# Attention on one core: the maximum over the scores, taken whole or in two halves of eight heads

## The chip, the cores and the metric

The kernel runs on one core of a Trainium2 chip. It is one program of 16000 instructions for a residual stack of eight stages. The metric is the device time of one execution in microseconds (us). The core has five engines that run beside each other and wait for each other through semaphores: TensorE (PE in the rows, PEld for its weight loads) for matrix products, VectorE (DVE), ScalarE (ACT), GpSimd (POOL), and SyncE (SP), which here only issues transfers. Products land in PSUM, eight banks of 512 floats for each of 128 partitions; the rest lies in SBUF.

## The reference

The input x is 16 sequences of 128 tokens with 128 features. Four pairs of blocks are added to it in turn, each on a layer norm of x: a windowed attention and a routed expert block (stage 0), then three cross attentions, each followed by another feed-forward block. The change sits in the three cross attentions, which the reference writes alike:

```python
qh = (q @ Wq.T + bq).reshape(B, L, H, E)          # B=16, L=128, H=16 heads, E=8
kh = (k @ Wk.T + bk).reshape(B, S, H, E)          # S=77 context tokens
scores = jnp.einsum('blhe,bshe->bhls', qh, kh)
scores = scores * tau[:, None, None, :] + delta[:, None, None, :]
a = jax.nn.softmax(scale * scores, axis=-1)
out = jnp.einsum('bhls,bshd->blhd', a, vh).reshape(B, L, D)
return out @ Wo.T + bo
...
x = x + _L1_xcond_ref(_layernorm(x, axis=-1), ctx_1024, ctx_1024, condB_tau[:, None], ...)
```

For one sequence the scores are 128 rows (tokens) of 16 heads times 77 context tokens, 1232 numbers a row. The softmax needs the maximum over each 77 of them.

## The kernel before

The function `attention` is called three times (L = 1, 2, 3). It treats one of the 16 sequences, a *tile* n, per step t of a loop that is written out for t = -5 to 20, and each engine has its own written order of the work in a step. The tiles are staged: TensorE, ScalarE, GpSimd and VectorE work on different tiles in the same step.

What happens to tile n, with the names that the rows show:

- TensorE turns the normalised rows and makes the queries (L1003, L1006), then the scores: L1025, eight product instructions into banks 0 to 3, four heads in each, and L1028, which adds delta to them. The scores have one buffer (`b_scores`), so the scores of tile n wait until both subtractions of tile n-1 are done: `after(pe, shifted, 2 * n)`.
- VectorE takes the maximum of all 16 heads in one reduce (L864, 1232 numbers to 16), and subtracts it in two halves of eight heads (L870, 616 numbers each), from PSUM into `exps`, a ring of EB = 4 buffers. Each half adds one to the semaphore `shifted`.
- ScalarE takes the exponential of each half in place (L935). VectorE sums it (L877) and inverts the sum (L878), one step later. GpSimd multiplies (L820).
- Three steps later TensorE transposes the 16 heads of `exps` in four groups of four (L955, function `turn`), each of which adds one to `pT_psum`; ScalarE copies each group out of PSUM (L898), and TensorE multiplies it with the values (L962, `weigh`). The output product follows (L1011 to L1013).

Two orders matter around the change. On TensorE a step runs: groups 0 and 1 of tile t-3, the front work, the scores of tile t+1, then groups 2 and 3 of tile t-3. Groups 2 and 3 of a tile m so come right behind the scores of tile m+4. On VectorE a step runs: maximum and subtractions of tile t, sum of tile t-1, and in the steps t = -5, -1, 3 and 7 the moments (L259, L262) of four tiles that the layer norm needs.

Because `exps` is a ring of four, the subtraction of tile n overwrites tile n-4. VectorE therefore waits until all four groups of tile n-4 are transposed:

```python
after(dve, pT_psum, 4 * (n - EB + 1))
```

`after` leaves out a wait for zero or less, so tiles 0 to 3 have none. `order.link(instruction)` adds a semaphore to a VectorE instruction and makes VectorE wait for it, so that the next instruction reads finished data. After the attention the feed-forward stage begins while its last tiles still run (`following`).

Of the kernel before, what the change touches and what calls it, by code (L numbers as in the profile page):

```python
# [18 lines left out]
ALU = mybir.AluOpType  # L19
AX = mybir.AxisListType.X  # L20
# [67 lines left out]
def after(engine, semaphore, value):  # L88

    if not isinstance(value, int) or value > 0:  # L90
        engine.wait_ge(semaphore, value)
# [13 lines left out]
def valid(n):  # L105
    return not isinstance(n, int) or 0 <= n < NB


def spread(ap, axis, n):

    shape = list(ap.shape)
    return ap.unsqueeze(axis).broadcast_to(shape[:axis] + [n] + shape[axis:])
# [627 lines left out]
def attention(nc, r, L, ffn, blanks=None):  # L740

    with ExitStack() as ctx:
# [6 lines left out]
        def sem(name):  # L749
            return signal(ctx, nc.semaphore(f"at{L}_" + name))  # L750
# [49 lines left out]
        with nc.Block() as block:  # L800
            @block.sync
            def _(sp):
                if blanks is not None:
                    blank_rows(sp, r, blanks, blanked)
                following.sync(sp)
# [41 lines left out]
            @block.vector  # L847
            def _(dve):
                v = nc.vector
                order = Chain(nc.vector, order_s, sem("settled"))  # L850

                def moments(i):

                    after(dve, xn_ready, 4 * (i - 1))
                    norm.take_moments(order, i % 2, [r.x[:, n, :] for n in range(i * G, i * G + G)])

                for t in STEPS:
                    n = t
                    if valid(n):

                        dve.wait_ge(scores_psum, n + 1)
                        scores = b_scores[:, :, SC].rearrange("p g (j s) -> p g j s", s=S)
                        mx4 = mx[:, :].rearrange("p (g j) -> p g j", g=4)
                        order.link(v.tensor_reduce(mx4, scores, AX, ALU.max))  # L864

                        after(dve, pT_psum, 4 * (n - EB + 1))
                        e = exps[n % EB][:, :, :].rearrange("p (g j) s -> p g j s", g=4)
                        for h in range(2):
                            two = slice(2 * h, 2 * h + 2)
                            v.tensor_tensor(e[:, two], scores[:, two], spread(mx4[:, two], 3, S), ALU.subtract).then_inc(shifted, 1)  # L870
                    n = t - 1
                    if valid(n):

                        dve.wait_ge(exps_ready, 2 * n + 2)
                        after(dve, probs_ready, n - 1)
                        after(dve, rtotal_ready, n)
                        order.link(v.tensor_reduce(total[:, :], exps[n % EB][:, :, :], AX, ALU.add))  # L877
                        v.reciprocal(rtotal[n % 2][:, :], total[:, :]).then_inc(rtotal_ready, 1)  # L878
                    n = t + 5
                    if valid(n) and n % G == 0:  # L880
                        moments(n // G)
                    if t == FIRST:

                        for k, (n0, n1) in enumerate(K_PARTS):
                            dve.wait_ge(k_psum, k + 1)
                            v.tensor_copy(kT[:, n0:n1, :], r.bank[k][:, 0:(n1 - n0) * S].rearrange("p (n s) -> p n s", s=S))
                        dve.wait_ge(k_psum, 4)
                        v.tensor_tensor(tau_bq[:, :], b_tau_bq, r.tau[:, :], ALU.mult).then_inc(kT_ready, 1)
                following.vector(dve)
# [1213 lines left out]
```

## Time and profile before

| | |
|---|---|
| Median of 3 runs (lowest to highest) | 753.27 us (752.17 to 754.34) |
| The profiled execution's own time | 751.88 us |
| Its span, first to last instruction | 750.2 us |
| TensorE busy | 547.3 us (73%) |
| VectorE busy | 496.7 us (66%) |
| GpSimd busy | 416.2 us (55%) |
| ScalarE busy | 357.7 us (48%) |
| VectorE L864, maximum, 48 times | 68.7 us |
| VectorE L870, subtraction, 96 times | 72.3 us |
| VectorE L877, sum, 48 times | 68.5 us |
| Granted TensorE clock, mean | 0.864 |

The three attentions lie at about 150 to 255 us, 300 to 400 us and 565 to 670 us. A row of the timeline gives the start in the span, how long the instruction (or a merged run of them, x2 or x8) took, its engine, line and shapes, and in brackets how long the engine sat idle before it and what the profile names as the releaser. Matmul ends are modelled. The releaser is inferred: where several semaphores are waited for, it is the one whose work ended last.

### The profile page before, as it was taken

To read this page: it belongs to the slowest core of one execution; us is meant where nothing else is said; L and a number is where in the kernel's file an instruction comes from. 1 tells how busy PE (TensorE), PEld (TensorE's weight loads), DVE (VectorE), ACT (ScalarE), POOL (GpSimd) and SP (SyncE) were. 2 spreads that over 40 slices of the span, in tenths; PEclk is the share of its full clock that TensorE was granted. 3 is DMA by queue.
4 is the path that set the end of the run, shared out by engine and by line. 5 is a ranking of instruction groups with operands and counts; after the bars stand their busy time and mean duration, and the time that the engine had idled before them with its cause. 6 is when DMAs were issued, how large, how long until landed. Compare 5 with 4: busy or idle time off the path is not lost. (4 is left out here: it accounts for less than half of the span.)

```text
span 750.2 us, 16000 instructions
## 1 busy us (share of the span) xinstructions
PE 547.3 (73%) x5295; PEld 448.4 (60%) x5296; DVE 496.7 (66%) x1306; ACT 357.7 (48%) x909; POOL 416.2 (55%) x516
## 2 busy tenths in 40 slices
PE   2774998777999724779998202999746899983596
PEld 1664998745777513457777102888634577763595
DVE  4967566669888684599886650555456988866132
ACT  2250665346788400367885000555314678850363
POOL 4804233258875575578753673466605877547144
PEclk9995899988999955889999555999969799995699
DMA  4088000099960000897000111222130000012231
GB/s 143 14 261 256 1 1 0 0 140 151 149 106 2 1 1 0 172 204 133 2 2 2 37 53 53 68 76 72 36 113 0 1 3 15 16 31 98 72 96 42
DMA packets 58023, 49.22 MB, mean 66 GB/s; under 512 B 5256, under 2 KB 52046, under 8 KB 57947
## 3 DMA queue, kind: packets, MB, share of 16 engines
q1 hardware_dynamic: 53262, 39.81, 26.3%
q0 software_dynamic: 3872, 7.40, 2.9%
q10 hardware_dynamic: 816, 1.07, 0.5%
q8 instruction: 42, 0.69, 0.4%
q14 instruction: 31, 0.25, 0.1%
HBM read 20.19 MB, written 28.13 MB: 64 GB/s over the span
## 5 line engine op out<-in xcount | busy, mean ns | idle before, releaser
L820 POOL TENSOR_TENSOR at_exps<-at_exps,at_rtotal 128x1232 f32<-128x1232 f32 x48 | 108.0, 2250 | 67.2 <-DVE at_rtotal L878 66.9
L898 ACT ACTIVATE at_pT<-banks 77x512 f32<-77x512 f32 x192 | 103.7, 590 | 29.7 <-PE banks L955 29.7
L955 PE MATMUL banks<-ident,at_exps 128*77 128x128 f32 x768 | 107.3, 284 | 6.7 <-ACT at_pT L898 4.2
L955 PEld LDWEIGHTS banks<-ident,at_exps 128*77 128x77 f32 x768 | 86.9, 151 | 33.2 <-issue 25.5
L864 DVE TENSOR_REDUCE at_mx<-banks 128x16 f32<-128x1232 f32 x48 | 68.7, 1432 | 27.5 <-PE banks L1028 27.2
L870 DVE TENSOR_TENSOR at_exps<-banks,at_mx 128x616 f32<-128x616 f32 x96 | 72.3, 795 | 1.6
L877 DVE TENSOR_REDUCE at_total<-at_exps 128x16 f32<-128x1232 f32 x48 | 68.5, 1426 | 2.6 <-ACT at_exps L935 2.6
L1532 POOL DMA_INDIRECT gf_y_rows<-gf_y,gf_target x46 | 45.4, 987 | 41.2 <-DVE gf_y L1649 29.9
L935 ACT ACTIVATE at_exps<-at_exps 128x616 f32<-128x616 f32 x96 | 64.3, 718 | 4.7 <-DVE at_exps L870 4.7
L962 PE MATMUL banks<-at_pT,at_v_wide 77*32 77x128 f32 x1536 | 62.5, 280 | 0.1
L1025 PE MATMUL banks<-at_k_wide,at_qT 32*128 32x308 f32 x384 | 40.9, 496 | 23.1 <-DVE at_exps L870 13.2
L962 PEld LDWEIGHTS banks<-at_pT,at_v_wide 77*32 77x32 f32 x1536 | 36.4, 109 | 16.0 <-issue 15.7
L366 POOL DMA_INDIRECT gf_scratch<-gf_sort_rows,gf_sort_pos_i x32 | 31.2, 976 | 21.8 <-DVE gf_sort_pos_i L360 12.7
L1259 ACT ACTIVATE rf_hidden<-banks,rf_b 128x128 f32<-128x128 f32 x128 | 34.9, 382 | 12.1 <-PE banks L1305 12.0
L843 POOL TENSOR_SCALAR at_xn<-x_res,at_norm_moments,at_norm_rstd 128x128 f32<-128x128 f32 x48 | 38.1, 795 | 1.3
L825 POOL TENSOR_TENSOR at_k_wide<-at_kT,mask 128x308 f32<-128x308 f32 x48 | 33.7, 702 | 7.1 <-PE banks L1028 5.1
L917 ACT ACTIVATE at_xnT<-banks 128x128 f32<-128x128 f32 x48 | 13.2, 274 | 50.5 <-PE banks L1003 29.8
L267 POOL TENSOR_TENSOR rf_norm_var_eps<-rf_norm_moments,eps 128x1 f32<-128x1 f32 (+1 forms) x20 | 4.0, 200 | 58.8 <-DVE rf_norm_moments L262 58.8
L1879 POOL DMA_INDIRECT out<-sf_total,sf_target x19 | 18.8, 989 | 31.1 <-DVE sf_total L1959 29.6
L1305 PE MATMUL banks<-rf_xnT,rf_w 128*128 128x128 f32 x256 | 34.3, 291 | 0.4 <-issue 0.4
L1025 PEld LDWEIGHTS banks<-at_k_wide,at_qT 32*128 32x128 f32 x384 | 16.2, 193 | 29.6 <-ACT at_qT L923 14.2
L1313 PE MATMUL banks<-raw_L_W,rf_hidden 128*128 x256 | 33.8, 282 | 0.0
(394 smaller groups left out, 1345.8 us busy)
## 6 DMA issues: line engine op xcount, KB each, us to landing
gf_scratch<-blank SPq DMA_DIRECT2D x19, 520.0 KB, 13.7
sf_scratch<-blank SPq DMA_DIRECT2D x9, 1028.0 KB, 21.7
gf_rows<-gf_scratch SPq DMA_DIRECT2D x23, 130.0 KB, 2.2
sf_rows<-sf_scratch SPq DMA_DIRECT2D x19, 128.5 KB, 2.1
raw_L_W<-in_L_ffn_W SPq DMA_DIRECT2D x1, 2048.0 KB, 10.8
L_W<-in_L_ffn_W SPq DMA_DIRECT2D x2, 1024.0 KB, 7.0
at_exps<-gf_y_rows SPq DMA_DIRECT2D x4, 512.0 KB, 5.5
L_We<-in_L_ffn_We SPq DMA_DIRECT2D x1, 1024.0 KB, 8.0
```

The lines of the kernel that those rows point to most:

```text
L820: p_.tensor_tensor(e[:, :, :], e[:, :, :], spread(rtotal[n % 2][:, :], 2, S), ALU.mult).then_inc(probs_ready, 1)
L843: p_.tensor_scalar(xn[n % 2][:, :], r.x[:, n, :], norm.moments[:, i % 2, k, 0:1], norm.rstd[:, i % 2, k:k + 1], ALU.subtract, ALU.mult).th ...
L864: order.link(v.tensor_reduce(mx4, scores, AX, ALU.max))
L870: v.tensor_tensor(e[:, two], scores[:, two], spread(mx4[:, two], 3, S), ALU.subtract).then_inc(shifted, 1)
L877: order.link(v.tensor_reduce(total[:, :], exps[n % EB][:, :, :], AX, ALU.add))
L898: s.activation(pT[:, Q4 * k:Q4 * k + Q4, :], b_pT[k % 2][0:S, :], ACT.Copy).then_inc(pT_ready, 1)
L935: s.activation(e, e, ACT.Exp, scale=scale).then_inc(exps_ready, 1)
L955: last = m_.transpose(b_pT[k % 2][0:S, T * i:T * i + T], exps[n % EB][:, Q4 * k + i, :], r.ident[:, :])
L962: last = m_.matmul(b_heads[32 * j:32 * j + 32, 0:T], v_wide[n % 2][:, at:at + 32], pT[:, Q4 * k + j, :], start=(k == 0), stop=(k == 3), sk ...
L1025: m_.matmul(b_scores[:, g, SC], qT[n % 2][rows, :], k_wide[n % 2][rows, :, :], start=True, stop=False, skip_group_check=True)
L1259: last = s.activation(hidden[p][k][:, c, :], b_hidden[p][k][:, T * c:T * c + T], ACT.Gelu, bias=b1[:, n * K + k, c:c + 1])
L1532: g_.indirect_dma_start(y_rows, bass.IndirectOffsetOnAxis(target[s % 4][:, j:j + 1], 0), y[s % 2][:, j, :], None, bounds_check=NB * T * K ...
```

## The change

The one reduce over 16 heads is replaced by two over eight heads, one in front of each subtraction. It stands inside the loop over the halves now, and so behind the wait on `pT_psum`, which before stood between the reduce and the first subtraction. Line numbers behind this place fall by one (L870 becomes L869, L877 L876, L955 L954); the reduce is L868.

```diff
                         dve.wait_ge(scores_psum, n + 1)
                         scores = b_scores[:, :, SC].rearrange("p g (j s) -> p g j s", s=S)
                         mx4 = mx[:, :].rearrange("p (g j) -> p g j", g=4)
-                        order.link(v.tensor_reduce(mx4, scores, AX, ALU.max))
-
                         after(dve, pT_psum, 4 * (n - EB + 1))
                         e = exps[n % EB][:, :, :].rearrange("p (g j) s -> p g j s", g=4)
                         for h in range(2):
                             two = slice(2 * h, 2 * h + 2)
+                            order.link(v.tensor_reduce(mx4[:, two], scores[:, two], AX, ALU.max))
                             v.tensor_tensor(e[:, two], scores[:, two], spread(mx4[:, two], 3, S), ALU.subtract).then_inc(shifted, 1)
```

VectorE, attention 1, from the moments in step 3 to the sum after tile 4, before; `at_mx` holds the maxima, `at_total` the sums, and in brackets is what an instruction waits for:

```order
L262 BN_AGGR at_norm_moments<-at_norm_stats 128x2 x3
L864 TENSOR_REDUCE at_mx<-banks 128x16 [waits at1_scores_psum]
L870 TENSOR_TENSOR at_exps<-banks,at_mx 128x616 [waits at1_pT_psum,at1_dve_order]
L870 TENSOR_TENSOR at_exps<-banks,at_mx 128x616
L877 TENSOR_REDUCE at_total<-at_exps 128x16 [waits at1_rtotal_ready,at1_probs_ready,at1_exps_ready]
```

The same place with the change:

```order
L262 BN_AGGR at_norm_moments<-at_norm_stats 128x2 x3
L868 TENSOR_REDUCE at_mx<-banks 128x8 [waits at1_pT_psum,at1_scores_psum]
L869 TENSOR_TENSOR at_exps<-banks,at_mx 128x616 [waits at1_dve_order]
L868 TENSOR_REDUCE at_mx<-banks 128x8
L869 TENSOR_TENSOR at_exps<-banks,at_mx 128x616 [waits at1_dve_order]
L876 TENSOR_REDUCE at_total<-at_exps 128x16 [waits at1_rtotal_ready,at1_probs_ready,at1_exps_ready]
```

The wait on `pT_psum` has moved from the first subtraction to the first reduce, and a second reduce with a wait behind it stands between the subtractions.

TensorE, attention 1, in step 4, where the scores of tile 5 and groups 2 and 3 of tile 1 are issued (the same before and after, but for the line numbers; this is before):

```order
L1025 MATMUL banks<-at_k_wide,at_qT 128x308 [waits at1_shifted,at1_k_wide_ready,at1_front_taken]
L1025 MATMUL banks<-at_k_wide,at_qT 128x308 x3
L1028 MATMUL banks<-delta,ones_rows 128x308 x4
L955 MATMUL banks<-ident,at_exps 77x128 [waits at1_pT_ready]
L955 MATMUL banks<-ident,at_exps 77x128 x3
L955 MATMUL banks<-ident,at_exps 77x128 [waits at1_pT_ready]
L955 MATMUL banks<-ident,at_exps 77x128 x3
```

Nothing moves here: the transposes that `pT_psum` counts for tile 5 follow its scores, and the next scores wait for `shifted`.

## Rows read from the trace of the kernel before

**Rows 1.** Costliest groups: busy us, mean ns of one | idle before, releaser
```profile
L864 DVE TENSOR_REDUCE at_mx<-banks 128x16 f32<-128x1232 f32 x48 | 68.7, 1432 | 27.5 <-PE banks L1028 27.2
...
L935 ACT ACTIVATE at_exps<-at_exps 128x616 f32<-128x616 f32 x96 | 64.3, 718 | 4.7 <-DVE at_exps L870 4.7
```

**Rows 2.** Windows of attention 3: length, busy us (count) per engine, clock
```profile
core 0: us, PE busy (x) PEld busy (x) DVE busy (x) ACT busy (x) POOL busy (x), PEclk, DMA share, GB/s
572.00:601.00 29.00, 22.07 (x221) 15.79 (x217) 26.28 (x36) 18.52 (x38) 21.00 (x24) 0.82 0.01 1
601.00:638.00 37.00, 35.68 (x476) 26.47 (x473) 32.60 (x43) 29.88 (x70) 27.89 (x29) 1.00 0.03 9
```

**Rows 3.** Timeline of attention 3, steady tile 7: start us, us, engine, line, shapes
```profile
606.15 0.80 PE L1025 MATMUL banks<-at_k_wide,at_qT 32*128 32x308 f32 x8
...
606.77 0.31 PE L1028 MATMUL banks<-delta,ones_rows 3*128 3x308 bf16 x4
...
607.01 1.10 PE L955 MATMUL banks<-ident,at_exps 128*77 128x128 f32 x8
607.12 1.44 DVE L864 TENSOR_REDUCE at_mx<-banks 128x16 f32<-128x1232 f32 x1 [0.73 <-PE banks L1028]
...
608.14 1.08 ACT L898 ACTIVATE at_pT<-banks 77x512 f32<-77x512 f32 x2
608.60 1.51 DVE L870 TENSOR_TENSOR at_exps<-banks,at_mx 128x616 f32<-128x616 f32 x2
...
608.88 1.07 PE L955 MATMUL banks<-ident,at_exps 128*77 128x128 f32 x8 [0.19 <-POOL at_exps L820]
...
610.02 1.43 DVE L877 TENSOR_REDUCE at_total<-at_exps 128x16 f32<-128x1232 f32 x1
...
611.49 0.80 PE L1025 MATMUL banks<-at_k_wide,at_qT 32*128 32x308 f32 x8
```

**Rows 4.** Timeline of attention 3, VectorE's moments and the reduce of tile 8
```profile
611.65 0.81 DVE L259 BATCH_NORM_STATS2 at_norm_stats<-x_res 128x6 f32<-128x128 f32 x4
...
612.90 1.41 DVE L864 TENSOR_REDUCE at_mx<-banks 128x16 f32<-128x1232 f32 x1
```

**Rows 5.** Timeline of the stage after attention 1, a reduce of 512 elements
```profile
251.64 0.69 DVE L155 TENSOR_REDUCE ql_act_scale<-ql_act 128x16 f32<-128x512 f32 x1
```

**Rows 6.** Timeline of attention 2, fill: tile 0 to the products of tile 6
```profile
313.05 1.51 DVE L870 TENSOR_TENSOR at_exps<-banks,at_mx 128x616 f32<-128x616 f32 x2
...
314.70 0.80 PE L1025 MATMUL banks<-at_k_wide,at_qT 32*128 32x308 f32 x8 [1.62 <-DVE at_exps L870]
...
318.58 1.43 DVE L877 TENSOR_REDUCE at_total<-at_exps 128x16 f32<-128x1232 f32 x1
...
320.21 1.38 DVE L864 TENSOR_REDUCE at_mx<-banks 128x16 f32<-128x1232 f32 x1
...
321.62 1.51 DVE L870 TENSOR_TENSOR at_exps<-banks,at_mx 128x616 f32<-128x616 f32 x2
...
328.11 0.80 PE L1025 MATMUL banks<-at_k_wide,at_qT 32*128 32x308 f32 x8 [0.73 <-ACT at_qT L923]
...
328.98 1.10 PE L955 MATMUL banks<-ident,at_exps 128*77 128x128 f32 x8
...
333.85 0.80 PE L1025 MATMUL banks<-at_k_wide,at_qT 32*128 32x308 f32 x8 [1.12 <-DVE at_exps L870]
...
338.96 0.80 PE L1025 MATMUL banks<-at_k_wide,at_qT 32*128 32x308 f32 x8
```

**Rows 7.** Timeline of attention 3, fill: tiles 4 and 5 on TensorE
```profile
589.14 1.41 PE L1025 MATMUL banks<-at_k_wide,at_qT 32*128 32x308 f32 x8 [0.61 <-DVE at_exps L870]
...
590.73 1.99 PE L955 MATMUL banks<-ident,at_exps 128*77 128x128 f32 x8
...
595.63 0.80 PE L1025 MATMUL banks<-at_k_wide,at_qT 32*128 32x308 f32 x8
```

**Rows 8.** Timeline of attention 3, drain: products 14, 15 and the last sum
```profile
643.47 0.80 PE L1025 MATMUL banks<-at_k_wide,at_qT 32*128 32x308 f32 x8
...
648.35 0.80 PE L1025 MATMUL banks<-at_k_wide,at_qT 32*128 32x308 f32 x8
...
654.80 1.44 DVE L877 TENSOR_REDUCE at_total<-at_exps 128x16 f32<-128x1232 f32 x1 [0.86 <-ACT at_exps L935]
```

## The prediction

> **What bounds the kernel now.** I read the busy shares and the slices first: no engine is busy throughout, so the answer has to come from the stretch that is changed, the three attention stages. Next came the costly groups, with what ended the idle time before them. The max-reduce L864 waits on TensorE's bias products L1028, 27.2 us over 48 times; the exponentials L935 wait only 4.7 us on the subtraction [rows 1]. So in attention VectorE mostly waits for TensorE. The windows say when: in attention 3 the granted clock is 0.82 while the pipeline fills (572 to 601) and 1.00 afterwards, with TensorE busy 35.68 of 37.00 us [rows 2].
>
> The timeline of one steady tile [rows 3] gives the loops. The reader is to see score products starting at 606.15 and again at 611.49, a period of **5.34 us**. Inside it TensorE rests once, 0.19 us before the second pair of transpose groups (608.88); the page puts this to POOL, but ScalarE's copies of the first pair's results (608.14, two in 1.08, so the first done near 608.68) explain it too. VectorE has time: its reduce starts at 607.12, 0.04 after L1028 ends (606.77 + 0.31), the two subtractions end at 608.60 + 1.51 = 610.11, and the next products start 1.38 later. TensorE needs those subtractions, since the scores have one PSUM buffer, but it gets them early. That 1.38 us is all that can hide what the change adds.
>
> **The change, part by part.**
>
> *The wait moves.* Before, the wait on `pT_psum` stood between reduce and subtraction; now the first reduce has it (order pieces, VectorE). For tile n it asks for all four transpose groups of tile n-4, and TensorE does the last two of these right behind the score products of tile n (order piece, TensorE). So the first reduce can no longer start at 607.12: the transposes L955 run 607.01 to 608.11 [rows 3], and it starts near 608.15, which is 2.00 after the products' start. The reduce used to lie beside these transposes; that cover is lost, about 1.03 us a tile. For tiles 0 to 3 the wait is left out.
>
> *The reduce is split.* 48 reduces become 96 of half the size, and each half has its own link wait. The trace has no such half in PSUM. A reduce of 512 elements takes 0.69 [rows 5] and one of 1232 takes 1.43 (L877, [rows 3]), so 616 fewer save 0.74/720 x 616 = 0.63: my estimate is 0.81 behind a wait (from 1.44) and 0.75 back to back (from 1.38, [rows 6]). After a reduce the subtraction starts 0.03 later (320.21 + 1.38 to 321.62, [rows 6]). Two subtractions together take 1.51 at 0.80 each, so an instruction behind a subtraction starts 0.71 after it. From the first reduce to the end of the second subtraction: 0.81 + 0.03 + 0.71 + 0.75 + 0.03 + 0.80 = 3.13, against 2.99 before (607.12 to 610.11): **0.14 more per tile**. Bounds: 0.00, if the halves cost exactly half, and 0.29, if the second half also takes 0.81 and starts only when the subtraction has ended (0.09 later). I take 0.14, since the 512-element reduce is the nearest row.
>
> *The new loop.* From products to products over VectorE: 2.00 + 3.13 + 0.15 (subtraction end 313.05 + 1.51 to products 314.70, [rows 6]) = **5.28 us**. TensorE's period is 5.34, so the steady tiles just stay hidden, with 0.06 left of 1.38. What is late next shows in four places, told as the delay of the score products.
>
> (a) Fill of attention 1 and 2 (the rows are of attention 2). VectorE is the loop already, as the idle of 1.62 and 1.12 before the products shows [rows 6]. Tiles 1 to 5 lose 0.14 each: 5 x 0.14 = 0.70 at tile 5 (333.85). Here the wait is idle for tile 4, as its transposes end at 328.98 + 1.10 = 330.08 and its reduce starts at about 333.70 - 2.99 = 330.71. Tile 6 came 5.11 later (338.96) and now takes 5.28: 0.87. Tile 7: 0.87 - 0.06 = 0.81.
>
> (b) The normalisation step. At tile 7 VectorE also does the moments of four tiles, 611.65 to 612.90 = 1.25 [rows 4]. VectorE's own round is then 0.81 + 0.03 + 0.71 + 0.75 + 0.03 + 0.71 to the sum reduce, 1.63 from there to the next instruction (318.58 to 320.21, [rows 6]), and 1.25: 5.92. Products 7 + 2.00 + 5.92, then 3.07 for tile 8 (its first half back to back), then 0.15 = 11.14 to products 9, against 2 x 5.34 = 10.68: +0.46, so 1.27. TensorE's 0.19 us of rest takes up part; what lasts is 1.08.
>
> (c) The drain. Towards the end TensorE has less per tile: products 14 to 15 are 648.35 - 643.47 = 4.88 apart [rows 8]. With a loop of 5.28 that is +0.40: **1.48 us** for each of attention 1 and 2.
>
> (d) Attention 3 fills at the low clock: its transposes take 1.99 and end at 592.72 [rows 7]. The delay of tile 4 is 4 x 0.14 = 0.56, so its first reduce waits till 593.32, products 5 start 3.13 + 0.15 later at 596.60, against 595.63: 0.97. Tile 7 is two rounds on, 10.56 against 10.52 (606.15, [rows 3]): 1.01. Then +0.46, less 0.19, plus 0.40 = 1.68. At the end the chain goes over VectorE's last sum reduce (654.80): first reduce of tile 15 at 648.35 + 1.68 + 2.00 = 652.03, the sum of tile 14 3.04 later, the last sum 1.63 after that, 656.70: +1.90.
>
> Sum: 2 x 1.48 + 1.90 = **+4.9 us**. The profiled execution took 751.88 (span 750.2 and 1.68 around it), so 756.8 there; the median is 753.27, 1.39 above it, so I forecast **758.1**.
>
> *The early first half* is costed at nothing. The first eight heads are subtracted some 0.6 us sooner in the fill, but ScalarE's second exponential, which the sum needs, comes 0.14 later; in steady tiles ScalarE is in its own queue until long after.
>
> **Rivals.** (1) *The second half waits for the full end of the first subtraction.* Then the split costs 0.23 a tile and the loop is 5.37, above 5.34, so every steady tile loses too. Attention 1 and 2: 5 x 0.23 = 1.15, tile 6 1.41, tile 7 1.44, tile 9 0.46 and two rounds of 0.09, 2.08, then 0.03 for each of five tiles and 0.49 in the drain: 2.7. Attention 3 by the same steps: 3.1. Sum 8.6, **761.9**. With 0.81 for the second half as well (0.29, loop 5.43) it is 11.3, 764.6. For it: 0.06 is a thin margin. Against it: the sum reduce starts at 610.02, 0.71 after the second subtraction, without waiting for its end [rows 3].
> The Trainium skill (VectorE: DVE Perf Modes, The DRAIN you can't avoid) says that a Vector instruction does not start until the pipeline of the one before is empty, which would make this rival the forecast. By that, the trace does not agree, as the 0.71 beside 0.80 shows; the same page's section Two Vector instructions with no wait between them lets one that isn't held start earlier.
>
> (2) *The low clock reaches attention 1 and 2.* Their fill has the same idle, now longer, but no second slow tile: products 4 to 5 are 333.85 - 328.11 = 5.74 apart, in attention 3 595.63 - 589.14 = 6.49 [rows 6, 7]. A slow tile would cost 0.75 and bring the wait of (d), 0.27: two of them +2.0, **760.1**.
>
> (3) *The moved wait costs nothing*, because the transposes are done earlier than the modelled ends say, and the split alone counts: 3 x 0.70 = 2.1, **755.4**; with halves at exactly half and the wait as in (c) and (d) about 1.0, 754.3. Against it: the reduce, too, starts 0.04 behind the modelled end of what it waits for, as in [rows 3].
>
> (4) *Faster: the exponentials decide.* If the three idle spells of ScalarE before L935 (4.7 us, [rows 1]) lay on the path, each would shrink by 0.63: -1.9, **751.4**. It decides only where the sum is late for want of exponentials. Against it: VectorE waits for them once an attention, 0.86 at its end [rows 8], where ScalarE itself is held by TensorE.
>
> **How the numbers follow.** Forecast 0.47 (its own range 756 to 760), rival 1 0.25, rival 2 0.10, rival 3 0.13, rival 4 0.05. A measurement tells about 0.3% from no change, 2.3 us: forecast, rivals 1 and 2 lie above that, rival 3 within, rival 4 mostly within. Slower 0.82, same 0.14, faster 0.04. The range runs from between rival 3's two values to near rival 1's upper end: 754.8 to 764.2.
>
> **What would show it.** In the profile after: two reduces of 0.75 to 0.81 per tile, the first starting just behind L954's second group (about 2.0 after the products) instead of 0.04 behind L1027; TensorE's steady period still 5.34 with the products 0.06 from waiting; a TensorE wait on the subtraction of some 0.4 us once after the moments, and in the last two tiles. A steady period above 5.34 speaks for rival 1, a first reduce that follows the bias products directly for rival 3, slow transposes in attention 1 for rival 2. The forecast is wrong if attention grows by less than 0.7 us or more than 2.5 us a stage, or if the loss lies outside attention.

## The result and the profile after

The kernel with the change took **769.05 us** (median of 6 runs, 767.30 to 773.49), the kernel before on the same chip 752.72 (6 runs, 752.03 to 754.34). The ratio is **1.022**, with a 95% interval of 1.019 to 1.025: it is slower by about 16 us. The forecast was 758.1, with a range that ended at 764.2. The direction was right and the size was not: the loss is more than three times the 4.9 us that the sum gave.

The profiled execution took 769.92 us, its span is 768.2 (before 750.2) and its granted clock 0.849 on average (before 0.864). The page's costly groups of the kernel after, in the columns of [rows 1]:

```profile
L868 DVE TENSOR_REDUCE at_mx<-banks 128x8 f32<-128x616 f32 x96 | 76.0, 792 | 31.0 <-PE banks L954 20.9
L869 DVE TENSOR_TENSOR at_exps<-banks,at_mx 128x616 f32<-128x616 f32 x96 | 76.8, 800 | 3.3
...
L934 ACT ACTIVATE at_exps<-at_exps 128x616 f32<-128x616 f32 x96 | 64.4, 718 | 5.9 <-DVE at_exps L869 5.8
L1024 PE MATMUL banks<-at_k_wide,at_qT 32*128 32x308 f32 x384 | 41.5, 500 | 33.2 <-DVE at_exps L869 31.3
```

The maximum costs 76.0 us of VectorE in place of 68.7, but the last column says more. Before, the reduce waited for the bias products [rows 1]; now most of its idle time ends with the transposes L954. And TensorE's score products now stand idle for 33.2 us, 31.3 of them for the subtractions. The view of waits has this with counts (engine and line that waited, what it waited for: us in total, times, longest). In the kernel after TensorE waits for the subtraction 40 times:

```profile
PE banks L1024 <- DVE at_exps L869: 31.3, 40, 3.2
...
DVE at_mx L868 <- PE banks L954: 20.9, 32, 1.9
```

In the kernel before it did so 10 times, while the stages fill:

```profile
PE banks L1025 <- DVE at_exps L870: 13.2, 10, 1.6
```

So the wait came back in the steady tiles. The timeline shows one of them, in attention 3 of the kernel after, to be read beside [rows 3]:

```profile
615.20 0.80 PE L1024 MATMUL banks<-at_k_wide,at_qT 32*128 32x308 f32 x8 [0.21 <-DVE at_exps L869]
...
616.07 1.10 PE L954 MATMUL banks<-ident,at_exps 128*77 128x128 f32 x8
...
617.28 0.80 DVE L868 TENSOR_REDUCE at_mx<-banks 128x8 f32<-128x616 f32 x1 [0.59 <-PE banks L954]
...
618.11 0.80 DVE L869 TENSOR_TENSOR at_exps<-banks,at_mx 128x616 f32<-128x616 f32 x1
...
618.83 0.79 DVE L868 TENSOR_REDUCE at_mx<-banks 128x8 f32<-128x616 f32 x1
619.65 0.80 DVE L869 TENSOR_TENSOR at_exps<-banks,at_mx 128x616 f32<-128x616 f32 x1
620.37 1.43 DVE L876 TENSOR_REDUCE at_total<-at_exps 128x16 f32<-128x1232 f32 x1
...
620.59 0.80 PE L1024 MATMUL banks<-at_k_wide,at_qT 32*128 32x308 f32 x8 [0.21 <-DVE at_exps L869]
```

The period is 620.59 - 615.20 = **5.39 us**; it was 5.34. The loop closes exactly: from the products to the first reduce 2.08 (617.28 - 615.20), from there to the end of the second subtraction 3.17 (619.65 + 0.80 - 617.28), and 0.14 to the next products. TensorE rests 0.21 us in each tile, ahead of the products, with the subtraction as releaser.

**Where the 18.0 us of span went.** From the first to the last score products, attention 1 grew from 76.37 to 81.04 us (+4.67), attention 2 from 75.94 to 78.99 (+3.05) and attention 3 from 76.73 to 79.77 (+3.04). From the last score products to the next stage's moments, attention 2 lost 1.02 (10.94 to 11.96) and attention 3 1.28 (10.68 to 11.96); from attention 1's last to attention 2's first score products it was 0.67. A low clock behind attention 2's drain added 1.44. That is 15.2 us. Of the rest, the stretch from the gated feed-forward stage's mixed rows to attention 3's keys is +3.55 (15.52 to 19.07), but nothing ties that to the change: one to four of its four groups of last products run at a low clock, another number from profile to profile. The same kernel once more had 16.71 there, the kernel before with idle products in its fills 16.72, and a kernel slower than the changed one, the one with an idle instruction of 104 numbers, 15.68 (the kernels stand below). The stages ahead of attention 1 gave 1.81 back, and +1.1 is spread over what is left.

The low clock in the fill of attention 1 of the kernel after, TensorE's tiles 3 to 5:

```profile
171.32 1.41 PE L1024 MATMUL banks<-at_k_wide,at_qT 32*128 32x308 f32 x8 [2.89 <-DVE at_exps L869]
...
176.35 1.41 PE L1024 MATMUL banks<-at_k_wide,at_qT 32*128 32x308 f32 x8 [0.80 <-ACT at_qT L922]
...
177.95 1.99 PE L954 MATMUL banks<-ident,at_exps 128*77 128x128 f32 x8
...
180.88 1.99 PE L954 MATMUL banks<-ident,at_exps 128*77 128x128 f32 x8
...
184.64 0.80 PE L1024 MATMUL banks<-at_k_wide,at_qT 32*128 32x308 f32 x8
```

Tiles 4 to 5 take 184.64 - 176.35 = 8.29 us. The granted clock of this stretch is 0.50, the low one of its two levels. In attention 2 it is 1.00 in tile 4, and tiles 4 to 5 take 5.94 (before 5.74, [rows 6]). In attention 1 both transpose groups are at 1.99 in place of 1.10, and the first reduce of tile 5 can no longer run beside the slow pair.

### The profile page after: what moved, and what is told of

It reads as the page before. It is cut to its first block and busy times, and to the rows that moved or that the text cites. A ratio compares the mean times of both kernels' runs of the same rounds, so it can differ in the third digit from the quotient of the medians.

```text
span 768.2 us, 16048 instructions
## 1 busy us (share of the span) xinstructions
PE 559.1 (73%) x5295; PEld 457.8 (60%) x5296; DVE 506.6 (66%) x1354; ACT 358.4 (47%) x909; POOL 415.3 (54%) x516
## 5 line engine op out<-in xcount | busy, mean ns | idle before, releaser
L820 POOL TENSOR_TENSOR at_exps<-at_exps,at_rtotal 128x1232 f32<-128x1232 f32 x48 | 107.9, 2247 | 81.2 <-DVE at_rtotal L877 81.2
L954 PE MATMUL banks<-ident,at_exps 128*77 128x128 f32 x768 | 110.9, 290 | 2.1 <-ACT at_pT L897 2.1
L954 PEld LDWEIGHTS banks<-ident,at_exps 128*77 128x77 f32 x768 | 89.5, 155 | 28.2 <-issue 27.9
L868 DVE TENSOR_REDUCE at_mx<-banks 128x8 f32<-128x616 f32 x96 | 76.0, 792 | 31.0 <-PE banks L954 20.9
L869 DVE TENSOR_TENSOR at_exps<-banks,at_mx 128x616 f32<-128x616 f32 x96 | 76.8, 800 | 3.3
L876 DVE TENSOR_REDUCE at_total<-at_exps 128x16 f32<-128x1232 f32 x48 | 68.5, 1426 | 0.4
L1024 PE MATMUL banks<-at_k_wide,at_qT 32*128 32x308 f32 x384 | 41.5, 500 | 33.2 <-DVE at_exps L869 31.3
L961 PEld LDWEIGHTS banks<-at_pT,at_v_wide 77*32 77x32 f32 x1536 | 36.9, 111 | 16.2 <-issue 15.2
## 6 DMA issues: line engine op xcount, KB each, us to landing
raw_L_W<-in_L_ffn_W SPq DMA_DIRECT2D x1, 2048.0 KB, 10.8
```

Of the source, the lines that this page charges most:

```text
L820: p_.tensor_tensor(e[:, :, :], e[:, :, :], spread(rtotal[n % 2][:, :], 2, S), ALU.mult).then_inc(probs_ready, 1)
L868: order.link(v.tensor_reduce(mx4[:, two], scores[:, two], AX, ALU.max))
L954: last = m_.transpose(b_pT[k % 2][0:S, T * i:T * i + T], exps[n % EB][:, Q4 * k + i, :], r.ident[:, :])
L961: last = m_.matmul(b_heads[32 * j:32 * j + 32, 0:T], v_wide[n % 2][:, at:at + 32], pT[:, Q4 * k + j, :], start=(k == 0), stop=(k == 3), sk ...
L1024: m_.matmul(b_scores[:, g, SC], qT[n % 2][rows, :], k_wide[n % 2][rows, :, :], start=True, stop=False, skip_group_check=True)
```

## The experiments

Theory after the result: two loops run beside each other, TensorE's at 5.34 us and VectorE's at (products to first reduce) + (reduce to end of subtractions) + 0.14, and the longer one sets the steady period. The moved wait makes VectorE's loop 5.2, the split adds 0.2 more, and only the two together come above 5.34. To this come the low clock in the fills and a longer drain. The rival is that each part has its own price (split halves on PSUM, an extra link, a blocked reduce) and the two simply add up.

**One part alone: the split without the moved wait.** The wait stands between the first half's reduce and its subtraction.

```diff
-                        after(dve, pT_psum, 4 * (n - EB + 1))
...
                             order.link(v.tensor_reduce(mx4[:, two], scores[:, two], AX, ALU.max))
+                            if h == 0:
+                                after(dve, pT_psum, 4 * (n - EB + 1))
```

> The split alone: two reduces of eight heads, but the wait on pT_psum stands behind the first of them, as it did before the change. Loop theory (the parts are cheap alone, and only together lift VectorE's round of about 5.40 us over TensorE's 5.34): the first reduce starts 0.04 behind the bias products again, the steady period of the score products is 5.34, only the five VectorE-bound tiles of the fill pay 0.19 each, about 1 us per attention, 3 us in all, some 756 us. Split theory (the second reduce and its wait cost the time by themselves): 763 us or more, and products that wait for the subtraction in steady tiles.

Measured: 756.95 us (754.70 to 760.65, 12 runs), against 753.4 of the kernel before in the same batch; ratio 1.0048 (1.0025 to 1.0070). The steady period is 5.34. The rows of attention 3 show why: in the last two, of one tile, the first half's reduce lies beside the transposes again, and only the subtraction waits for them, 0.29 us.

```profile
603.39 0.74 DVE L867 TENSOR_REDUCE at_mx<-banks 128x8 f32<-128x616 f32 x1
...
604.88 0.79 DVE L867 TENSOR_REDUCE at_mx<-banks 128x8 f32<-128x616 f32 x1
...
608.09 0.80 DVE L867 TENSOR_REDUCE at_mx<-banks 128x8 f32<-128x616 f32 x1
609.18 0.80 DVE L870 TENSOR_TENSOR at_exps<-banks,at_mx 128x616 f32<-128x616 f32 x1 [0.29 <-PE banks L955]
```

**The other part alone: the whole reduce behind the wait.**

```diff
+                        after(dve, pT_psum, 4 * (n - EB + 1))
                         order.link(v.tensor_reduce(mx4, scores, AX, ALU.max))
-
-                        after(dve, pT_psum, 4 * (n - EB + 1))
```

> The move alone: one reduce over sixteen heads as before the change, but behind the wait on pT_psum. Loop theory: round of VectorE 0.87 + 1.10 + 0.11 + 2.99 + 0.15 = 5.22, below 5.34, so the steady period stays 5.34; the drain loses 5.22 - 4.88 = 0.34 per attention, attention 3 a little more in its fill, 1.5 to 2.5 us in all, some 755 us. Move theory (the lost cover costs the time by itself): 763 us or more, and a steady period above 5.34.

Measured: 759.37 us (755.77 to 760.87, 7 runs), ratio 1.0073 (1.0047 to 1.0098). A steady tile of attention 3:

```profile
642.69 1.44 DVE L865 TENSOR_REDUCE at_mx<-banks 128x16 f32<-128x1232 f32 x1 [0.73 <-PE banks L955]
644.16 1.50 DVE L870 TENSOR_TENSOR at_exps<-banks,at_mx 128x616 f32<-128x616 f32 x2
```

From the reduce to the end of the subtractions it is 2.97 us (644.16 + 1.50 - 642.69), which makes VectorE's loop 2.08 + 2.97 + 0.14 = 5.19. TensorE's period stays 5.34 and VectorE waits 0.73 for the transposes, where the changed kernel waits 0.59. The time is some 4 us above the 755 expected: behind the last score products attention 2 and 3 lost 0.88 and 1.09 us more, for which the expectation had nothing, and tiles 4 to 5 of attention 3 took 8.19 in place of 6.49, at the low clock. The profiled execution (755.77) was the fastest of the seven, so the rest of the median's loss stands in no row.

One part alone so costs 3.6 us and the other about 6.0, some 9.5 together, and both at once 16 to 18. In attention 2, which none of these kernels spends at a low clock in tile 4, the score products grow by 0.92 and 0.31, and by 3.05 with both. The rival that the prices add up has fallen. Of the 3.05, the steady tiles' own 0.05 each are the smallest part. The fill makes the products 0.96 late (tile 5), the moments raise that from 1.34 to 2.21 (tile 9), and the last two tiles from 2.43 to 3.05. With the whole reduce behind the wait, the products are 0.24 late at tile 9, and at tile 11 this is won back, since VectorE's loop of 5.19 leaves room under 5.34; with both parts nothing of it is won back.

**The changed kernel once more, in the same batch.** Nothing is edited.

> The changed kernel once more, for a second profile beside the others on one chip: the steady period and the fill's VectorE round must come out the same (5.39 to 5.40, 4.30). What is open is the low clock: if the slow tile in attention 1 (8.3 us) and the slow final products of the stage after attention 2 belong to the kernel, they come again; if they come by chance, the profile differs there by 2 to 4 us.

Measured: 771.57 us (768.55 to 772.68, 4 runs), ratio 1.0231 (1.0193 to 1.0269). Attention 1 again has tiles 4 to 5 in 8.29 us, attention 3 in 7.01. The stretch behind the gated stage was 16.71 this time, so its 19.07 is no fixed part of the loss.

**The changed kernel with TensorE kept busy in the fills.** In tiles 1 to 4 of each attention TensorE does 24 products that nothing needs, ahead of the score products, where it waited for VectorE.

```diff
+                        if 1 <= n <= 4:
+                            pe.wait_ge(v_ready, 2 if n < 4 else 3)
+                            idle = r.bank[5] if n < 4 else r.bank[6]
+                            for _ in range((0, 6, 6, 10, 2)[n]):
+                                m_.matmul(idle[:, T:2 * T], r.ident[:, :], r.ident[:, :], start=True, stop=True, skip_group_check=True)
```

> The changed kernel, with 24 extra 128x128 products per attention (6, 6, 10, 2) that TensorE does into an unused part of PSUM while it waits for the subtractions of tiles 0 to 3; nothing reads them. Clock theory (a large part of the loss is TensorE at the low clock after longer idle): the fill stays at the high clock, tile 4 to 5 takes 5.9 instead of 8.3 us in attention 1 and 7.0 in attention 3, and the time falls by 4 to 6 us, to some 764 us. Loop theory without the clock: within 1 us of the changed kernel, 769 us.

Measured: 766.54 us (765.64 to 768.41, 4 runs), ratio 1.0175 (1.0140 to 1.0210), 5.0 us under the changed kernel beside it. No transposes of the fills are slow any more, as in attention 1, where the rows above had 1.99:

```profile
176.57 1.10 PE L954 MATMUL banks<-ident,at_exps 128*77 128x128 f32 x8
178.18 1.10 PE L954 MATMUL banks<-ident,at_exps 128*77 128x128 f32 x8
181.73 0.80 PE L1029 MATMUL banks<-at_k_wide,at_qT 32*128 32x308 f32 x8 [1.40 <-DVE at_exps L869]
```

Tiles 4 to 5 take 6.03 us in each of the three stages, and the steady period is still 5.39. So the changed kernel pays some 5 us for the low clock of its fills. The kernel before gains 2.8 by the same products (below, in another batch), which leaves some 2 us of the loss to this clock. With busy fills in both kernels, 766.54 and 751.37, some 15 us remain: the clock is not the main cause.

**Three doses without any split.** If only VectorE's time in the loop counts, then the whole reduce behind the wait must cost as much as the changed kernel as soon as something else on VectorE fills the loop to the same length. Each of these kernels puts an instruction on VectorE that nothing needs between the whole reduce and the first subtraction: of 16 numbers, of 104, and two of 128.

```diff
+        junk = sb("junk", [T, 256])
...
                         order.link(v.tensor_reduce(mx4, scores, AX, ALU.max))
+                        v.tensor_tensor(junk[:, 0:104], r.iota128[:, 0:104], r.iota128[:, 0:104], ALU.max)
```

> The whole reduce behind the moved wait, with one VectorE instruction of 16 numbers that nothing needs between the reduce and the first subtraction; nothing is split. By the trace of the whole reduce behind the wait VectorE's loop is 0.87 + 1.10 + 0.11 + 2.99 + 0.15 = 5.22 us a tile; an instruction of 16 numbers should add some 0.08: 5.30, still under TensorE's 5.34. Theory (only VectorE's time in the loop counts, and 5.34 is the point from which it decides): steady period 5.34, the fills lose 5 x 0.08 a stage, the drains about as much again, so some 761 against the 759.4 of the kernel without it. Rival (the cost comes from splitting as such: two instructions on the banks, a second link wait): likewise about 761.

> As before, but the idle VectorE instruction has 104 numbers, some 0.18 us, as much as the split adds; the maximum is still one reduce. Theory (VectorE's time in the loop against 5.34): 5.22 + 0.18 = 5.40, so the steady period becomes 5.39 to 5.40 as in the changed kernel, the wait of TensorE on the subtraction comes back in every steady tile, and the time is near the changed kernel's, 765 to 770. Rival (the split as such costs): the steady period stays 5.34 and only the fills and drains lose, 3 x (5 x 0.18 + 0.2) = 3.3 more than without the instruction, some 762 to 763.

> Two idle VectorE instructions of 128 numbers each between the whole reduce and the first subtraction, some 0.40 us together. Theory: loop 5.22 + 0.40 = 5.62, steady period 5.62, so about 0.28 a tile over ten steady tiles, 0.40 in each of five fill tiles and some 0.7 in the drain: 5.5 a stage, 16 in all above 759.4, some 774 to 780. Rival (the split as such costs): 5 x 0.40 a stage and a little in the drain, about 767.

Measured, beside the kernel before at 754.18 us (17 runs): 771.23 (4 runs; ratio 1.0221, 1.0176 to 1.0267), 774.43 (4 runs; 1.0288, 1.0238 to 1.0339) and 807.29 (4 runs; 1.0727, 1.0678 to 1.0776). All three are slower than was expected (761, 765 to 770, 774 to 780): the idle instructions took longer than estimated, and the smallest dose, meant to stay under 5.34, did not. A steady tile of attention 3 with 16 numbers shows why:

```profile
612.33 2.25 POOL L821 TENSOR_TENSOR at_exps<-at_exps,at_rtotal 128x1232 f32<-128x1232 f32 x1 [1.60 <-DVE at_rtotal L880]
612.83 1.44 DVE L866 TENSOR_REDUCE at_mx<-banks 128x16 f32<-128x1232 f32 x1 [0.58 <-PE banks L957]
614.30 0.30 DVE L867 TENSOR_TENSOR at_junk<-iota 128x16 f32<-128x16 f32 x1
614.53 1.49 DVE L872 TENSOR_TENSOR at_exps<-banks,at_mx 128x616 f32<-128x616 f32 x2
```

The 16 numbers hold the subtraction back by 0.23 us, from 614.30 to 614.53, where GpSimd's multiply ends (612.33 + 2.25 = 614.58); without that multiply beside it (tile 4, 609.02 to 609.11) the same instruction held it back by 0.09. So the dose was 0.23, and the loop came above 5.34. With the doses as they came out, the period is told by one sum. In the table the reduce to the end of the subtractions is read from one steady tile of attention 3 of each kernel, and the loop is 2.08 + that + 0.14:

| kernel | reduce to end of subtractions | VectorE's loop | steady period | time |
|---|---|---|---|---|
| whole, behind the wait | 2.97 | 5.19 | 5.34 | 759.4 |
| changed (split, behind the wait) | 3.17 | 5.39 | 5.39 | 769 to 772 |
| whole, and 16 numbers | 3.19 | 5.41 | 5.41 | 771.2 |
| whole, and 104 numbers | 3.28 | 5.50 | 5.50 | 774.4 |
| whole, and two of 128 | 4.02 | 6.24 | 6.24 | 807.3 |

The period is the longer of 5.34 and the loop in every row, with one reduce as with two. Where the loop is the longer, its three parts follow each other and must add up to the period; what the rows show is that 2.08 and 0.14 stay as they are, and that it needs no split. In the steady tiles the split costs only by its length. That a kernel with no split and a loop of 5.41 also takes the time of the changed kernel is luck in part: in tiles 2 and 3 of each fill the idle instruction takes 1.03 and 0.67 us beside the multiply, so attention 2's products are 2.00 late at tile 5 (0.96 in the changed kernel), while attention 1's slow tile takes 6.91 in place of 8.29. No dose below 5.34 was reached, so that side of the rule rests on the kernels with one part alone.

**The kernel before with the same busy fills.** It has the low clock too, in attention 3 [rows 7]. The edit is that of the changed kernel above.

> The kernel before, with 24 products on TensorE that nothing needs in tiles 1 to 4 of each attention's fill, where it waits for VectorE. Theory (the low clock of attention 3's fill follows TensorE's idle stretches there and costs what the slow transposes of tile 4 show): no slow transposes in attention 3, tiles 4 to 5 of 5.7 to 6.0 in place of 6.49, about -0.5 to -1.5 us in all: 752 to 753. Rival (the clock has another cause, or the products get in the way of the real ones): no change, or up to +1.5 us.

Measured: 751.37 us (748.16 to 757.77, 12 runs), ratio 0.9972 (0.9947 to 0.9997). In attention 3 the score products of tile 4 are no longer slow (0.80 in place of 1.41), but its transposes still are, so the expectation missed there:

```profile
588.22 0.80 PE L1030 MATMUL banks<-at_k_wide,at_qT 32*128 32x308 f32 x8 [1.72 <-DVE at_exps L870]
589.09 1.22 PE L955 MATMUL banks<-ident,at_exps 128*77 128x128 f32 x8
...
591.25 1.99 PE L955 MATMUL banks<-ident,at_exps 128*77 128x128 f32 x8
...
594.29 0.80 PE L1030 MATMUL banks<-at_k_wide,at_qT 32*128 32x308 f32 x8
```

Tiles 4 to 5 take 6.07 us in place of 6.49, and attention 3 takes 75.74 from first to last score products in place of 76.73. In attention 1 a slow pair came at tile 5 instead: its transposes take 1.90 and 1.43 behind the products at 182.75, and attention 1 is 0.62 longer than before. So the idle products in part only move the low clock, and the gain is small.

**The same, with TensorE kept busy in the gated stage too.** 40 idle products stand in the 11.5 us in which TensorE waits for the mixed rows.

```diff
+            pe.wait_ge(y_ready, SLOTS)
+            for _ in range(40):
+                m.matmul(b_rowsT[0][:, 0:T], r.ident[:, :], r.ident[:, :], start=True, stop=True, skip_group_check=True)
             for i in range(NG):
                 pe.wait_ge(mixed_ready, i + 1)
```

> The kernel before with the 24 idle products in each attention's fill, and 40 more idle products on TensorE in the gated feed-forward stage, in the 11.5 us in which it waits for the mixed rows ahead of that stage's last products. Theory (these last products are slow, 1.92 us for eight in place of 1.05, because the clock has fallen in that idle stretch): the eight products take 1.05 each time, the stretch from the mixed rows to the next attention's keys takes about 14 us in place of 15.5 to 19, so 1 to 3 us less than with the fill's products alone, 748 to 750. Rival (the low clock there has another cause, or the idle products end after the mixed rows are ready and hold up the real ones): no gain, 751 to 754.

Measured: **749.03 us** (744.97 to 753.32, 6 runs), beside 753.54 of the kernel before; ratio 0.9916 (0.9882 to 0.9949). It lies below both kernels, by less than 1% of the kernel before. The first products behind the idle ones run at the high clock, but in the profiled execution (753.32 us) the clock then falls all the same:

```profile
539.13 9.20 PE L1797 MATMUL banks<-ident 128*128 128x128 f32 x80 [0.76 <-DVE gf_y L1654]
549.89 0.66 PE L1802 MATMUL banks<-ident,gf_mixed 128*128 128x128 f32 x4 [1.56 <-DVE gf_mixed L1663]
...
551.46 1.68 PE L1808 MATMUL banks<-L_Wf,gf_mixedT 128*128 128x128 f32 x8
552.93 1.06 PE L1802 MATMUL banks<-ident,gf_mixed 128*128 128x128 f32 x4
...
555.08 1.92 PE L1808 MATMUL banks<-L_Wf,gf_mixedT 128*128 128x128 f32 x8
...
558.76 1.05 PE L1808 MATMUL banks<-L_Wf,gf_mixedT 128*128 128x128 f32 x8
```

The first transposes take 0.66 (1.11 to 1.12 in the profiles without the idle products), the first two of the four groups of final products 1.68 and 1.92, the others 1.05. The expectation that all four take 1.05 missed, and the stretch from the mixed rows to the next attention's keys took 15.84 where about 14 was expected and the kernel before had 15.52. The time lay within the 748 to 750 expected, but this profile shows no gain in the gated stage. How much of the gain is the stage's and how much the spread of executions, these runs leave open.

## Why the prediction was wrong

**The new loop, 5.28 us: the step that failed.** The prediction put 2.00 + 3.13 + 0.15 = 5.28 against TensorE's 5.34 and left a margin of 0.06. Measured are 2.08 + 3.17 + 0.14 = 5.39. Two terms were too small. The first reduce starts 0.11 us behind the modelled end of the transposes (616.07 + 1.10 = 617.17, to 617.28), not 0.04 as behind the bias products [rows 3]: I had carried the delay of one pair of lines over to another. And the second half takes 0.79, not 0.75. I had scaled 0.75 from the 1.38 of [rows 6], which stands behind a reciprocal; the split alone shows both places, 0.74 behind the reciprocal (603.39) and 0.79 behind a subtraction (604.88), and only the second is the one that the change makes. Together with the products' own small shifts that is 0.11 (5.39 less 5.28), nearly twice the margin. The steady tiles, which were costed at nothing, lose 0.05 each, and TensorE's small rests, on which I counted to take up part of (b), can take up nothing any more.

**The moved wait** did what the prediction said. The first reduce is released by L954 in 32 of the waits, and the cover beside the transposes is gone.

**The split** was 0.14 a tile and is 0.18 to 0.20 (3.17, against 2.99 before and 2.97 behind the wait), within the bounds of 0.00 to 0.29.

**(a) The fill** gave 0.70 at tile 5 and measures 0.96 in attention 2; tile 7 has 1.29 in place of 0.81, as 0.05 is lost where 0.06 should have been won back.

**(b) The moments** were +0.46, of which 0.19 was to be taken up, so 0.27. Measured in attention 2: the delay goes from 1.34 at tile 8 to 2.21 at tile 9, +0.87, and nothing of it comes back. In attention 1 and 3 the same step is +0.59 and +0.60; what makes attention 2's larger stays open. Its products are 6.23 apart (354.51 to 360.74):

```profile
354.51 0.80 PE L1024 MATMUL banks<-at_k_wide,at_qT 32*128 32x308 f32 x8 [0.21 <-DVE at_exps L869]
360.74 0.80 PE L1024 MATMUL banks<-at_k_wide,at_qT 32*128 32x308 f32 x8 [1.05 <-DVE at_exps L869]
```

**(c) Products 14 to 15** gave +0.40 and measure +0.51; the delay at tile 15 is 3.05 where 1.48 was forecast. Above 2.5 us a stage, the prediction itself had called the forecast wrong.

**(d) Attention 3's slow tile** was forecast with 6.90 us for tiles 4 to 5 (596.60 less 589.70) and took 7.01: here the step held, to the 0.11 of the loop.

**The drain** was undersized. For attention 3 the prediction let the last sum come 0.22 us later against the last score products than before, and put nothing behind it; for attention 1 and 2 it had no term at all. Measured, the last sum starts 7.01 behind the products in place of 6.45, and then 0.72 more is lost on GpSimd's last multiply and the constants beside it. The rows of attention 3's end in the kernel after:

```profile
671.23 2.25 POOL L820 TENSOR_TENSOR at_exps<-at_exps,at_rtotal 128x1232 f32<-128x1232 f32 x1 [2.92 <-DVE at_rtotal L877]
671.29 1.44 DVE L876 TENSOR_REDUCE at_total<-at_exps 128x16 f32<-128x1232 f32 x1
...
673.45 2.50 DVE L333 TENSOR_SCALAR sf_sort_base<-iota 128x4 f32<-128x4 f32 x1
...
673.68 2.25 POOL L820 TENSOR_TENSOR at_exps<-at_exps,at_rtotal 128x1232 f32<-128x1232 f32 x1
...
676.24 0.87 DVE L259 BATCH_NORM_STATS2 sf_norm_stats<-x_res 128x6 f32<-128x128 f32 x4
```

The last two sums are now 1.85 us apart (669.44 to 671.29), before 2.57 (652.23 to 654.80), so GpSimd's last multiply stands in line behind the one before it (to 673.48). It starts 0.67 after the reciprocal's end, not 0.09 as before (656.27 + 0.25 to 656.61), and VectorE's small constant of 128x4 waits till it has ended. The kernel with the split alone lost 0.20 and 0.44 in these two drains, the one with the moved wait alone 0.88 and 1.09, so it is mostly the wait that bunches the last tiles.

**Rival 1** was said to give 761.9 to 764.6. Its mechanism did not occur: the second half's reduce starts 0.72 behind a subtraction of 0.80 (618.11 to 618.83), as the sum reduce did in [rows 3]. On this the Trainium skill (VectorE: DVE Perf Modes, The DRAIN you can't avoid) has the next instruction wait until the pipeline is empty, but lets one that is not held start earlier. The trace shows the earlier start here, 0.72 beside 0.80. But the rival's arithmetic, a loop just above 5.34 that every steady tile pays for, is what happened by other terms: it gave 2.7 for attention 1 or 2, and attention 2 measures 3.05. The sign that the prediction named for this rival, a steady period above 5.34, so came without it.

**Rival 2** happened in attention 1 and not in attention 2, and was larger than priced: the slow tile there costs 8.29 - 5.94 = 2.35, where the prediction had 0.75 and 0.27. It had taken one slow pair of transposes from [rows 7]; in attention 1 both pairs are slow. The kernel with the moved wait alone shows the same in attention 3 (8.19).

**Rivals 3 and 4** fell: the moved wait alone costs 6 us, and ScalarE waits longer for the subtractions (5.8 us in place of 4.7), not shorter.

**How far each step carried.** Of the 18.0 us of span the score products took 10.8, where the forecast had 4.6, the drains 3.0, where it had 0.2, and the low clock behind attention 2 took 1.4, where it had nothing; nothing ties the rest to the change. Attention 2, with tile 4 at the high clock, shows the longer loop: 3.05 us, twice the 1.48. Attention 1 lost 1.6 more, with the low clock in its tile 4.

In one sentence: the prediction treated a margin of 0.06 us, smaller than the error of the terms that it was made of, as if it were cover, and gave the case on its other side only one chance in four and too small a price, because the drains and the clock come on top of it.

## What to carry to other kernels

Where two engines' loops come as close as here (5.28 forecast against 5.34, about 1%), a change that lengthens the hidden one is worth two forecasts, one on each side of the margin, and each term of the loop has to be read from the very pair of lines that will stand there, the delay from release to start among them. Parts that cost little each can cost nearly twice their sum together, when only both of them bring the hidden loop above the other: the steady tiles lose little even then, but what is lost elsewhere is not won back. And a wait that moves ahead of a long instruction takes away the cover beside it: the reduce starts 1.1 us later in each tile here, out of a slack of 1.38 that looked like plenty.

## What the runs showed of the hardware

Some of VectorE's small instructions that work in SBUF alone stop beside GpSimd's multiply. The 128x4 constant above took 2.50 us, and ends when L820 ends (675.95 and 675.93); before, a 128x16 constant took 2.23 beside the same multiply, where its neighbours took 0.12 to 0.16 (kernel before, attention 3's end):

```profile
656.58 0.12 DVE L1889 TENSOR_SCALAR sf_sort_rows<-iota,lane 128x16 f32<-128x16 f32 x1
656.61 2.28 POOL L820 TENSOR_TENSOR at_exps<-at_exps,at_rtotal 128x1232 f32<-128x1232 f32 x1
...
656.68 2.23 DVE L334 TENSOR_SCALAR sf_sort_limits<-iota 128x16 f32<-128x16 f32 x1
```

The idle instruction of 16 numbers shows the spread in the view of its line (shortest, median and longest of 48, in ns):

```profile
L867 DVE TENSOR_TENSOR at_junk<-iota x48: 174/298/1033, 160.6 to 669.0; 128x16 f32<-128x16 f32 x48
```

The subtractions and maxima, which read PSUM, show no such thing: 0.80 and 0.79 beside L820 as elsewhere. Nor do the moments, which read SBUF: in the kernel after, four L259 take 0.81 from 627.38, with an L820 from 627.55 to 629.80 beside them. The Trainium skill (SBUF — State Buffer, Who interferes with whom) has a rule for this: a VectorE instruction with two inputs in SBUF contends with a GpSimd instruction that reads SBUF, and one in a two-port mode, which copies and the tensor_scalar of these constants can enter, contends with GpSimd too: the one that issues first keeps the shared ports for its whole instruction. The ends of the rows above agree with that, to 0.05 us; whether the constants ran in that mode no row shows. One row differs: the idle instruction at 609.02 took 0.17 us, while GpSimd's small L269 ran from 608.79 for 1.03 us, so not every GpSimd instruction held it up for its whole length.

The clock falls in the fills where TensorE waits, but which tiles it reaches changes. Ahead of the products of tile 3 TensorE sat idle for 2.89 us in attention 1 of the kernel after and for 3.24 in attention 2, and these products are slow in both; tile 4 then ran at a granted clock of 0.50 in attention 1 and of 1.00 in attention 2. In the kernel before, idle products brought slow transposes to tile 5 of attention 1. No row here tells which tile it will be.
